# One stage instead of two for the third layer of a graph network: row gathers begun during the score pass, rows kept in a DRAM ring

**Profiler page.** One profiled execution on the slowest core, in us unless ns is written; L12 is line 12 of the kernel. 1 busy time (PEld: TensorE's weight loads), 2 busy tenths in 40 slices (PEclk: granted clock), 3 DMA queues, 4 the chain that ended last, 5 costly groups with the idle time before them and its releaser, 6 DMA issues. The chain is left out here.

```text
span 5106.4 us, 61146 instructions
## 1 busy us (share of the span) xinstructions
PE 2514.7 (49%) x15195; PEld 2279.5 (45%) x15195; DVE 2018.5 (40%) x5316; ACT 819.5 (16%) x1866; POOL 3297.5 (65%) x3495
## 2 busy tenths in 40 slices
PE   3455555553444444438999644444544333333331
PEld 3344444443344344338999633333433233333331
DVE  3555555552222322237777522322232222222224
ACT  1122222221000000002222101111111111111112
POOL 0777777775777777741111377777776677777775
PEclk6555555555555555555555555555555555555655
DMA  3333333332232223322223222222222445544543
GB/s 86 80 80 80 82 82 79 80 80 48 54 55 55 55 55 57 55 39 81 85 84 83 66 53 69 65 65 65 65 69 59 110 131 133 132 130 130 133 133 98
DMA packets 382812, 414.09 MB, mean 81 GB/s; under 512 B 111946, under 2 KB 281374, under 8 KB 382606
## 3 DMA queue, kind: packets, MB, share of 16 engines
q0 software_dynamic: 108064, 223.66, 19.9%
q1 hardware_dynamic: 268050, 186.77, 13.5%
q10 hardware_dynamic: 6656, 3.21, 0.2%
HBM read 330.84 MB, written 83.80 MB: 81 GB/s over the span
## 5 line engine op out<-in xcount | busy, mean ns | idle before, releaser
L528 POOL DMA_INDIRECT G<-table,IC x3328 | 3150.8, 947 | 1115.8 <-issue 1056.4
L1318 PE MATMUL PS<-SEL,G 128*128 128x96 f32 x1664 | 384.1, 425 | 534.7 <-DMA G<-table,IC 534.6
L1318 PEld LDWEIGHTS PS<-SEL,G 128*128 128x128 f32 x1664 | 362.3, 330 | 557.6 <-issue 544.4
L2147 PE MATMUL PS<-SEL,G 128*128 128x96 f32 x1664 | 362.1, 406 | 457.3 <-DVE SEL L2187 457.3
L990 PE MATMUL PS<-SEL,GW 128*128 128x96 f32 x1664 | 387.8, 428 | 403.9 <-DVEq L1053 403.9
L2416 DVE TENSOR_TENSOR_SCAN GW<-BIG,GW,PS 128x512 f32<-128x512 bf16 x208 | 266.2, 1280 | 779.6 <-PE PS L2391 775.9
L2147 PEld LDWEIGHTS PS<-SEL,G 128*128 128x128 f32 x1664 | 338.0, 310 | 487.4 <-DVE SEL L2187 487.4
L990 PEld LDWEIGHTS PS<-SEL,GW 128*128 128x128 f32 x1664 | 362.7, 330 | 413.5 <-DVEq L1053 413.5
L2391 PE MATMUL PS<-IDENT,G 128*128 128x128 f32 x832 | 204.6, 427 | 678.9 <-DMA G<-table,IC 678.9
L2391 PEld LDWEIGHTS PS<-IDENT,G 128*128 128x128 f32 x832 | 163.1, 223 | 716.0 <-DMA G<-table,IC 529.5
L1963 POOL TENSOR_TENSOR GW<-BIG,WE 128x392 f32<-128x392 f32 x104 | 89.6, 862 | 512.4 <-ACT WE L1950 471.0
(11 more groups left out here) (302 smaller groups left out, 3508.1 us busy)
## 6 DMA issues: line engine op xcount, KB each, us to landing
running_max<-BIG SPq DMA_DIRECT2D x105, 512.0 KB
G<-table,IC POOLq DMA_INDIRECT x3328, 2.5
ROWS<-edge_places SPq DMA_DIRECT2D x209, 192.0 KB
G<-source_in_block SPq DMA_DIRECT2D x105, 256.0 KB, 3.2
BIG<-run_mask SPq DMA_DIRECT2D x104, 256.0 KB, 4.4
table<-BIG SPq DMA_DIRECT2D x49, 256.0 KB, 2.6
BIG<-xT SPq DMA_DIRECT2D x1, 3125.0 KB, 12.9
BIG<-x SPq DMA_DIRECT2D x24, 128.0 KB, 2.3
```

The lines of the kernel that those rows point to most:

```text
L528: pool.indirect_dma_start(out=G[:, b, u, 0:width], out_offset=None, in_=table, in_offset=bass.IndirectOffsetOnAxis(ap=IC[:, b * U + u:b * ...
L1318: last = t.matmul(PS[q][:, 0:W], G[:, b, u, 0:D], SEL[:, q, u, :], start=u == 0, stop=u == U - 1)
L2147: last = t.matmul(PS[q][:, 0:W], G[:, b, u, 0:D], SEL[:, q, u, :], start=u == 0, stop=u == U - 1)
```

**Starting point.**

| | before |
|---|---|
| median of 3 runs | 5110.25 us (5110.04 to 5110.57) |
| the profiled execution's own time | 5108.92 us |
| its span in the profile | 5106.4 us |
| PE / PEld busy in the span | 49% / 45% |
| DVE / ACT / POOL busy | 40% / 16% / 65% |
| score stage (`edges2v_near`) | about 2275 to 2885 us |
| gather stage (`edges2`) | about 2900 to 3945 us |
| highest rate in a slice of the profile (last stage) | 133 GB/s |

**Reference program.**

```python
# third layer; idx_j = src, idx_i = dst (sorted)
ei_all, ej_all = x @ w_i, x @ w_j
e = ei_all[idx_i] + ej_all[idx_j]
e = jnp.where(e > 0, e, 0.01 * e)
alpha = segment_softmax(e, idx_j, n)          # over the edges that leave one node
out = relu(segment_sum(alpha[:, None] * x[idx_j], idx_i, n))
x = layernorm(x + out)
# fourth layer: msg = x[src] @ weight[type] + bias[type], segment_max by dst, + x @ weight[4] + bias[4]
```

**Modification.**

`edges2v_near`, `store_sums` and `edges2` become one stage, `layer2`; the old ones stay for inputs that need their general form, and this input takes the new one. While the scores of two turns are computed, GpSimd gathers four groups of plain 128-element rows; a pair of gathered groups is stored to the DRAM ring `SPILL`, and its index list refilled, in the middle of the turn that follows, so the first 52 of the 104 groups lie in DRAM when the scores end. In the second pass every group is loaded back from `SPILL`, while the other 52 are gathered and stored. The inverse sum of each edge's source is no longer gathered: TensorE selects it with 24 bf16 matmuls a group from three bf16 parts of `RDEN`, and VectorE picks it out of PSUM. In the score pass the exponentials are applied while the one-hot places are copied out of PSUM (eight scaled ScalarE copies instead of two plain ones) and no longer on GpSimd. The load of `IDX3` moves to the short stage behind, and the product with the fifth matrix from one PSUM bank to another.

```diff
         T1 = dram("table1", (NP, D))
         V2 = dram("table2v", (NP, 2))
-        T2 = dram("table2", (NP, D + 1))
+        T2 = dram("table2", (NP, D))
         T3 = dram("table3", (R * NP, D))
+        SPILL = dram("rows_ahead", (GROUPS, P, U * D))
         IDX3D = dram("index3", (P, KP), I32)
         RUNS = dram("running_max", ((K + U) * P, D))
...
-        HI = SEL[:].rearrange("p q u n -> p (q u n)")[:, 0:KP]
+        HI = BIG[:, 4 * WIDE - KP:4 * WIDE]
...
-        def store_sums():
-            stored = sem("ss_stored")
-            with nc.Block() as block:
-                @block.sync
-                def _(sp):
-                    sp.dma_start(T2.rearrange("(b p) f -> p b f", p=P)[:, :, D:D + 1], RDEN[:].unsqueeze(2),
-                                 allow_slow_non_contiguous=True).then_inc(stored, 16)
-                    sp.wait_ge(stored, 16)
...
+            GS = GF[:, 0:RING * L].rearrange("p (b u f) -> p b u f", b=RING, u=U)
+            GSF = GF[:, 0:RING * L].rearrange("p (b l) -> p b l", b=RING)
+            LAND = [ROWSF[:], SELTF[:], PROD[:, 0:L], SIDE[:, 0:L]]
+            WEP = PS[4][:, W:W + 2 * U].rearrange("p (q u) -> p q u", q=2)
...
+            def spill(sp, group, slot, lap):
+                sp.wait_ge(gathered[slot], lap * (16 * U) + 16 * U)
+                pass_wait(sp)
+                sp.dma_start(SPILL[ds(group, 1)].rearrange("o p f -> p (o f)"), GSF[:, slot]).then_inc(kept_rows[slot], 16)
+            def more_indices(act, group, slot, lap):
+                act.wait_ge(gathered[slot], lap * (16 * U) + 16 * U)
+                pass_wait(act)
+                k = act.snap(group * U + 4 * U, min_val=0, max_val=K + AHEAD - U)
+                a.copy(IC[:, slot * U:(slot + 1) * U], SRC[:, ds(k, U)]).then_inc(ic_ready, 1)
...
+            def sp_group(sp, turn, b):
+                at = turn * RING + b
+                sp.wait_ge(pe_done, at + 1)
+                sp.wait_ge(kept_rows[b], turn * 16 + 32)
+                pass_wait(sp)
+                sp.dma_start(LAND[b], SPILL[ds(at, 1)].rearrange("o p f -> p (o f)")).then_inc(landed[b], 16)
+                sp.wait_ge(lo_hot, at + (GROUPS + 2))
+                pass_wait(sp)
+                sp.dma_start(LOB[:, 1 - b % 2, :], LOD[ds(turn * (RING * L) + (b + 1) * L, L)].unsqueeze(0)
+                             .to_broadcast([P, L])).then_inc(lo_in[1 - b % 2], 16)
+            def sp_sums(sp, reg, first, end, keep0):
+                with sp.Fori(first, end) as lap:
+                    for h in range(2):
+                        turn = lap * 2 + h
+                        for b in range(RING):
+                            i = edge(turn, b)
+                            sp.wait_ge(lo_hot, i + 2)
+                            pass_wait(sp)
+                            sp.dma_start(LOB[:, 1 - b % 2, :],
+                                         LOD[ds(turn * (RING * L) + (b + 1) * L, L)].unsqueeze(0)
+                                         .to_broadcast([P, L])).then_inc(lo_in[1 - b % 2], 16)
+                            sp.wait_ge(row_hot, i + 1)
+                            sp.wait_ge(terms, i + 1)
+                            at = group_of(sp, turn, b)
+                            pass_wait(sp)
+                            load_windows(sp, reg, at, b % 2, T2W, 3, row_in, win_in)
+                            if b == 1 and h == 0 and keep0:
+                                spill(sp, lap * 4 - 2, 2, lap - 1)
+                                spill(sp, lap * 4 - 1, 3, lap - 1)
+                            if b == 1 and h == 1:
+                                spill(sp, lap * 4, 0, lap)
+                                spill(sp, lap * 4 + 1, 1, lap)
+            def sp_laps(sp, first, end, nodes0, nodes1):
+                with sp.Fori(first, end) as lap:
+                    for h in range(2):
+                        turn = lap * 2 + h
+                        for b in range(RING):
+                            sp_group(sp, turn, b)
+                            if b == 1:
+                                for j in range(2):
+                                    spill(sp, lap * 4 + 52 + 2 * h + j, 2 * h + j, lap + 13)
+                        if (nodes0, nodes1)[h]:
+                            n, blk = chunk_of(turn)
...
+                def act_sums(act, first, end, fetch0):
+                    with act.Fori(first, end) as lap:
+                        for h in range(2):
+                            turn = lap * 2 + h
+                            for b in range(RING):
+                                i, q = edge(turn, b), b % 2
+                                k8 = act.snap(turn * (U * RING) + (b + 1) * U, min_val=U, max_val=K)
+                                act.wait_ge(z_ready, i + 2)
+                                a.activation(WE[:, q, :, 0], ZL[:, q, :, 0], ACT.Exp).then_inc(w_ready, 1)
+                                act.wait_ge(w_ready, i + 1)
+                                a.copy(NUM[:, ds(k8, U)], WE[:, q, :, 0])
+                                act.wait_ge(place_ready, i + 2)
+                                act.wait_ge(summed, i + 1)
+                                pass_wait(act)
+                                for u in range(U):
+                                    ins = a.activation(PLACE[:, q, u, :],
+                                                       PS[3 + 2 * q + u // 4][:, (u % 4) * P:(u % 4 + 1) * P],
+                                                       ACT.Copy, scale=WE[:, q, u, 0:1])
+                                ins.then_inc(place_copied, 1)
+                                if b == 1 and h == 0 and fetch0:
+                                    more_indices(act, lap * 4 - 2, 2, lap - 1)
+                                    more_indices(act, lap * 4 - 1, 3, lap - 1)
+                                if b == 1 and h == 1:
+                                    more_indices(act, lap * 4, 0, lap)
+                                    more_indices(act, lap * 4 + 1, 1, lap)
+                def act_laps(act, first, end, nodes0, nodes1, fetch0, fetch1):
+                    with act.Fori(first, end) as lap:
+                        for h in range(2):
+                            turn = lap * 2 + h
+                            nodes = (nodes0, nodes1)[h]
+                            n, blk = chunk_of(turn)
+                            if nodes:
+                                act.wait_ge(acc_chain, edge(turn, 0) + 1)
+                                copy_sums(act, S, n, blk, 2, False)
+                            if (fetch0, fetch1)[h]:
+                                for j in range(2):
+                                    more_indices(act, lap * 4 + 52 + 2 * h + j, 2 * h + j, lap + 13)
+                            if nodes:
+                                root(act, S, n + 1, 2)
+                                write_rows(act, S, n, blk, 2, X, False)
+                                copy_turned(act, S, n, 2)
...
+                @block.gpsimd
+                def _(pool):
+                    with pool.If(is_streamed(pool)):
+                        with pool.Fori(0, LAPS) as turn:
+                            for b in range(RING):
+                                pool.wait_ge(ic_ready, edge(turn, b) + 1)
+                                pool.wait_ge(kept_rows[b], turn * 16 + 16)
+                                pass_wait(pool)
+                                for u in range(U):
+                                    pool.indirect_dma_start(
+                                        out=GS[:, b, u, :], out_offset=None, in_=T2,
+                                        in_offset=bass.IndirectOffsetOnAxis(
+                                            ap=IC[:, b * U + u:b * U + u + 1], axis=0)).then_inc(gathered[b], 16)
+                    pool.nop()
...
+                def add_group(q):
+                    for u in range(U):
+                        last = t.matmul(PS[0][:, 0:NB], PLACE[:, q, u, :], BLOCK[:, q, u, :], start=False, stop=False)
+                    last.then_inc(summed, 1)
+                def own_sums(q):
+                    for u in range(U):
+                        for r in range(3):
+                            last = t.matmul(PS[7][:, u * NB:(u + 1) * NB], LOT[:, q, u * P:(u + 1) * P],
+                                            RSPLIT[:, r, :], start=r == 0, stop=r == 2)
+                    last.then_inc(own_ready, 1)
+                def pe_group(pe, turn, b):
+                    i, q = edge(turn, b), b % 2
+                    pe.wait_ge(lo_hot, i + (GROUPS + 4))
+                    pe.wait_ge(own_taken, i + 1)
+                    own_sums(1 - q)
+                    pe.wait_ge(sel_ready, i + 1)
+                    pe.wait_ge(landed[b], turn * 16 + 16)
+                    pe.wait_ge(added, i + 1)
+                    for u in range(U):
+                        last = t.matmul(PS[q][:, 0:W], LAND[b][:, u * D:(u + 1) * D], SEL[:, q, u, :],
```

(171 more changed lines are left out.)

303 lines of the change are left out of this document (256 added, 47 removed).

**Predicted.** It took GpSimd's gather issue to bound the old gather pass, and TensorE the score pass and new second pass. Gather pass -370, store between stages -20, scores and start +30: -360 us, so 4755 us, range 4680 to 4880.

**Outcome.** The edit saved 4.4% of the run time.

The changed kernel takes 4883.99 us (median of 8 runs, 4877.88 to 4893.55) against 5110.41 us before (8 runs): a ratio of 0.9558, 95% interval 0.9548 to 0.9569. It is 226 us faster; 355 us had been forecast, and the time lies 4 us above the range. The span of the profiled execution fell from 5106.4 to 4886.5 us.

A forecast was written before the change was run, and what follows sets the result against it.

The forecast's parts named there:

- this step: Gather pass: half of the 104 groups are gathered during the scores and hide there; gather pass 1040 to 670 us, -370.
- keep its 5.5 us a group: Score pass: 5.5 us a group stays with two gathers per turn hidden, 20 us of a turn of 22; 575 to 600 us.
- The eight scaled copies: Score pass: the scaled copies that go to ScalarE add a little to the 5.5 us a group.
- the size of the second pass: Second pass: TensorE is its limit, 104 x 4.6 + 23 x 6 = 620 us, with hand-overs to VectorE 670 us.
- 104 groups of 4.6 us: Second pass: TensorE needs 3.4 us of sums and 1.2 us for the new selection in each group.
- 23 times 6 us of node work: Second pass: per turn, relations of 4.0 us and about 2 us of turning and the last product.
- 50 us for hand-overs: Second pass: allowance for hand-overs to VectorE, raising its 620 us to 670 us.
- 30 had been put down: Scores and start: together +30 us in the sum.
- The rival for a slower kernel: Both passes: stores, loads and gathers share DMA engines at no more than 133 GB/s; kernel 5270 us; slower 0.04.
- The limit of the pass: Second pass: TensorE becomes its limit, with 3.4 us of sums and 1.2 us of new selection a group.

**Why the kernel got faster by less than forecast.**

**The gain is GpSimd's gathers, halved on the critical path.** In the kernel before, the gather stage was GpSimd issuing 832 gathers at 1.25 us each (0.94 busy, 0.30 issue), 1039 us, while TensorE was busy for less than half of it. The change lets 52 of the 104 groups be gathered beside the scores. That this was the limit was tested on the kernel before: with half of its gathers left out, that stage's gathers took 599 us and the kernel 430 us less. The prediction had this step right.

**The score pass carries the gathers for nothing.** The prediction expected it to keep its 5.5 us a group because it is TensorE's, and 575 to 600 us in all. From its first group to its end it took some 571 us, against 576 before, and 5.5 us a group; TensorE stayed full in it (564 of 570 us), with 409 gathers and their stores beside it. It began 15 us later than before and so ended 11 us later. The eight scaled copies that moved to ScalarE did not lengthen it either: ScalarE was busy for 264 of the 570 us.

**The step that failed is the size of the second pass: 670 us forecast, about 830 measured.** The sum held 104 groups of 4.6 us, 23 times 6 us of node work (finishing blocks of nodes between the groups), and 50 us for hand-overs between engines. It had no term for when SyncE could issue a load. The first two terms nearly came out: four groups without node work took 18.3 us, 4.6 each, and once the stalls were taken away a turn with node work took 25.0 us, so 6.7 for the nodes. What was missing is a stall at the start of every turn that follows node work, in which VectorE waited for the source places of the next group: 8.3 us on the mean of 22 turns, 182 us, and 193 us over the pass with three waits in its first turns. 104 x 4.6 + 23 x 6.7 + 193 = 826 us is nearly the whole pass.

**The cause of the stall is the order of SyncE's program.** SyncE issued the loads for the next turn behind a wait for the current turn's last node operation, because the stores of that operation's output stood at the end of the turn. The load for the next group's places needed nothing of that operation, but it was issued only after it, at the moment when VectorE wanted its bytes, so that 2.6 us until its issue and 5.7 us until VectorE could go on lay open. With the wait and the stores put behind the second group of the next turn, everything else as it was, the waits for the places fell from 193.0 to 9.9 us and the kernel by 180 us, to 0.9205 of the kernel before, or 4704 us of its 5110. The second pass then took 643 us: with the stall gone it lies 27 us below the 670 of the forecast, so 50 us for hand-overs was, if anything, too much. As it was, the pass was 158 us too long. The kernel missed by less, 129 us, mostly because the scores and their start cost 11 us more than before where 30 had been put down; that these errors went against each other is luck.

**It was not the rate of the DMA engines, and the bytes only in small part.** The rival for a slower kernel was a DMA limit at the 133 GB/s that the last stage showed. Between 3050 and 3500 us the second pass moved 172 GB/s as it was and 232 once the order was mended. With only half of the bytes through the DRAM ring the kernel took 28 us less. With the same wait and only the stores behind it moved away it took 37 us less, nearly all of it because SyncE came to the load of the places 1.3 us sooner in each turn. With the places issued ahead of the 512 KB of the ring's load it took 29 us less: they were issued 0.8 us sooner and landed 0.4 us sooner after their issue. The Trainium skill says, in "DMA: Bandwidth & Descriptors", "Queues, rings and completion order", that each DMA engine takes the descriptors of a ring in their order; the 0.4 us agree with that. The same page says in "Issuing engines are not separate DMA queues" that initiating transfers on several engines saves only the time on the sequencer, "which is usually small relative to the DMA itself". The issue was small here too, 0.33 to 0.36 us a load; it was a wait standing ahead of it in the same sequencer that cost 8.3 us a turn, which that sentence does not count. Whether the load of the places issued from another engine would have gone around the wait as well was not tried.

**The limit of the pass was named wrongly, at no cost.** The prediction had TensorE set the time of a group, with 3.4 us of sums and 1.2 us for the new selection. In the turns without node work it is VectorE that has hardly a gap, its eight operations adding to 4.5 of 4.6 us. TensorE's clock, granted 0.65 of full speed in this pass on the mean, went between its two levels: at the lower one a group took it 3.70 + 1.18 = 4.9 us, at the higher one 2.00 + 0.76 = 2.8 us, which left it room. That VectorE's 4.6 us are the 4.6 us forecast for TensorE is luck.

**What to carry to other kernels.**

When several streams of transfers share one issuing engine, read its program as one queue: a wait for late data delays every load behind it, however early that load's buffer was free. Put stores of late results behind the loads that the next step needs, and in a forecast ask for every load on the critical path when its issue becomes possible in program order, not only whether the DMA engines have room. A stage whose time is one engine's issue can give half of it to a stage that another engine fills, as long as somebody holds the rows; here a round trip through DRAM did that without slowing the score pass. What it cost the second pass is known only in part: half of its bytes were worth 28 us while the stall was there.

**What the hardware showed that was not expected.**

TensorE was busy for all of 500 us of the score pass, 2350 to 2850 us, and its granted clock stayed at 0.50, the level of 1.2 GHz. In the second pass, less busy and with stops of 9 us, it was granted 0.65 on the mean. In one turn of it the 16 records of a group's sums took 3.70 us behind such a stop, and in the last group, after three groups and the relations without a long stop, 2.00 us, the level of 2.4 GHz:

```profile
2350.00:2850.00 500.00, 500.00 (x5144) 500.00 (x5144) 347.82 (x1099) 236.24 (x966) 377.81 (x360) 0.50 0.63 179
```

```profile
3300.54 1.18 PE L2422 MATMUL PS<-PROD,GW 128*128 128x49 bf16 x24 [9.34 <-DVEq L2522]
...
3304.00 3.70 PE L2435 MATMUL PS<-SEL,ROWSF 128*128 128x96 f32 x16 [2.27 <-DVE SEL L2527]
...
3322.66 0.76 PE L2422 MATMUL PS<-PROD,GW 128*128 128x49 bf16 x24
...
3323.27 2.00 PE L2435 MATMUL PS<-SEL,SIDE 128*128 128x96 f32 x16
```

A stop of 9 us is not needed for the lower level: in the kernel without these stalls a turn had 3.70, 3.73, 3.73 and 2.00 us for its four groups with no stop above 2.6 us (its first and last group are shown):

```profile
3499.12 3.70 PE L2436 MATMUL PS<-SEL,ROWSF 128*128 128x96 f32 x16 [2.55 <-DVE SEL L2528]
...
3518.06 2.00 PE L2436 MATMUL PS<-SEL,SIDE 128*128 128x96 f32 x16
```

So a busy share of 100% in the profile does not by itself go with the higher level; what makes the difference between the two passes was not tried.
